# Windowed attention layers on eight cores: the mix of probabilities and values turned over, the softmax division ahead of it, and a new order on every engine

## What was changed

The mix has the values (64 x 64) stationary and the turned probabilities (64 x 32) moving, and gives features by tokens, head 0 of a pair in partitions 0 to 63 and head 1 in 64 to 127: the form that the projection wants. `turn_att` (8 transposes a step) and `attention` (3 multiplications on VectorE) go. The division by the sums moves ahead of the probabilities' transposes, as `normalise_probs` (2 multiplications on VectorE, in SBUF). The mix is cut into two halves of four pairs, each with a bank of its own. The projection goes to free columns of the bank `ffn_gate`. The order of the pieces is new on TensorE, ScalarE, VectorE and GpSimd, and some waits name other semaphores. The counts of all other matmuls, copies and DMAs stay.

```diff
...
 
         span = lambda at: ((slice(0, 64), slice(at, at + P)), (slice(64, P), slice(at + 1, at + 1 + P)))
         cut = lambda a, j: a[:, j * BANK:(j + 1) * BANK].rearrange("p (h d) -> p h d", d=HALF)
-        first, last = -2, STEPS + 1
+        first, last = -5, STEPS + 1
         block = ctx.enter_context(nc.Block())
 
         @block.sync
...
                     return
                 pe.wait_ge(scaled[K], 2 * m + 2)
                 if m >= 1:
-                    pe.wait_ge(att_out, 3 * m - 2 + 2 * j)
+                    pe.wait_ge(aT_out, 2 * m - 1 + j)
                 turn(K, j)
 
             def turn_q(m, j):
...
                     return
                 pe.wait_ge(scaled[Q], 2 * m + 2)
                 if m >= 1:
-                    if j == 1:
-                        pe.wait_ge(aT_out, 2 * m)
-                    else:
-                        pe.wait_ge(x1_out, 2 * m)
+                    pe.wait_ge(p_out, 2 * m - 1 + j)
                 turn(Q, j)
 
             def project_v(m, h):
...
             def turn_probs(m, j):
                 if not exists(m):
                     return
-                pe.wait_ge(exped, 2 * m + 2)
+                pe.wait_ge(normed, 2 * m + j + 1)
                 for q in range(4 * j, 4 * j + 4):
                     tp = pe.transpose(ring[j][:, q % 4 * P:q % 4 * P + P],
                                       probs[:, q, :, :].rearrange("p h k -> p (h k)"), shared.ident[:])
                 tp.then_inc(p_turned, 1)
 
-            def mix(m):
-                if not exists(m):
-                    return
-                pe.wait_ge(p_out, 2 * m + 2)
-                pe.wait_ge(v_out[0], 16 * values_by(m))
-
-                pe.matmul(ring[2][:, 0:1], shared.identb[:], mask8[:, 0, 0:1], start=True, stop=True, skip_group_check=True)
-                pe.wait_ge(v_out[1], 16 * values_by(m))
-                for q in range(PAIRS):
+            def mix(m, j):
+
+                if not exists(m):
+                    return
+                pe.wait_ge(p_out, 2 * m + j + 1)
+                if j == 0:
+                    pe.wait_ge(v_out[0], 16 * values_by(m))
+
+                    pe.matmul(ring[2][:, 0:1], shared.identb[:], mask8[:, 0, 0:1], start=True, stop=True, skip_group_check=True)
+                    pe.wait_ge(v_out[1], 16 * values_by(m))
+                for q in range(4 * j, 4 * j + 4):
                     for g in range(TILES):
                         for h in range(2):
-                            mm = pe.matmul(ring[2 + h][WIN * g:WIN * g + WIN, q * DH:q * DH + DH],
+                            mm = pe.matmul(tokens(ring[2 + j], h)[:, q % 4 * P + WIN * g:q % 4 * P + WIN * g + WIN],
+                                           tokens(val, h)[:, g, q * DH:q * DH + DH],
                                            tokens(pT, h)[:, q, WIN * g:WIN * g + WIN],
-                                           tokens(val, h)[:, g, q * DH:q * DH + DH],
                                            start=True, stop=True, skip_group_check=True)
-                            if q == PAIRS - 1 and g == TILES - 1:
-                                mm.then_inc(mixed, 1)
-
-            def turn_att(m, j):
-                if not exists(m):
-                    return
-                pe.wait_ge(att_out, 3 * m + 2 + j)
-                for q in range(4 * j, 4 * j + 4):
-                    tp = pe.transpose(ring[j][:, q % 4 * P:q % 4 * P + P],
-                                      att[:, q, :, :].rearrange("p h v -> p (h v)"), shared.ident[:])
-                tp.then_inc(a_turned, 1)
+                mm.then_inc(mixed, 1)
 
             def project_out(m):
                 if not exists(m):
...
                 l = layer_of(m)
                 pe.wait_ge(shared.o_in[l % 2], 16 * loads_of(l))
                 pe.wait_ge(aT_out, 2 * m + 1)
+                if m >= 1:
+                    pe.wait_ge(gelued, len(CHUNKS) * m)
+                    pe.wait_ge(x1_out, 2 * m)
                 for q in range(PAIRS):
                     if q == PAIRS // 2:
                         pe.wait_ge(aT_out, 2 * m + 2)
-                    mm = pe.matmul(ring[0][:, 0:P], w_o[:, l % 2, q, :], aT[:, q, :], start=(q == 0), stop=(q == PAIRS - 1))
+                    mm = pe.matmul(ffn_gate[:, ATT], w_o[:, l % 2, q, :], aT[:, q, :], start=(q == 0), stop=(q == PAIRS - 1))
                 mm.then_inc(projected, 1)
 
             def ffn_turn(m):
...
                 score(n)
                 project_v(n, 1)
                 ffn_turn_back(n - 1)
-                project(n + 1, Q, 1)
+                project(n + 2, K, 0)
+                project(n + 2, K, 1)
                 ffn_up(n - 1, ffn_gate, GATED, gates)
-                project(n + 2, K, 0)
+                project(n + 2, Q, 0)
+                ffn_up(n - 1, ffn_x, 0, vals)
+                project(n + 2, Q, 1)
                 turn_probs(n, 0)
                 turn_probs(n, 1)
-                ffn_up(n - 1, ffn_x, 0, vals)
-                mix(n)
-                project(n + 2, K, 1)
+                mix(n, 0)
+                turn_q(n + 1, 1)
+                mix(n, 1)
+                ffn_down(n - 1)
+                turn_q(n + 1, 0)
                 turn_k(n + 1, 0)
-                turn_att(n, 0)
+                project_out(n)
                 turn_k(n + 1, 1)
-                turn_att(n, 1)
-                ffn_down(n - 1)
-                project_out(n)
-                turn_q(n + 1, 1)
-                project(n + 2, Q, 0)
-                turn_q(n + 1, 0)
+                project_v(n + 1, 0)
                 ffn_turn(n)
-                project_v(n + 1, 0)
 
         @block.scalar
         def _(eng):
...
                     return
                 if m >= 1:
                     eng.wait_ge(projected, m)
-                eng.wait_ge(a_turned, 2 * m + j + 1)
-                eng.copy(aT[:, 4 * j:4 * j + 4, :].rearrange("p q t -> p (q t)"), ring[j][:]).then_inc(aT_out, 1)
+                eng.wait_ge(mixed, 2 * m + j + 1)
+                eng.copy(aT[:, 4 * j:4 * j + 4, :].rearrange("p q t -> p (q t)"), ring[2 + j][:]).then_inc(aT_out, 1)
 
             def affine(m):
                 if not exists(m):
...
             eng.wait_ge(x0_in, 2)
             eng.wait_ge(const_in, 48)
             for n in range(first, last):
-                attention_out(n - 1, 0)
-                attention_out(n - 1, 1)
-                keys_out(n, 0)
-                square(n + 1, K, 1)
-                keys_out(n, 1)
-                queries_out(n, 1)
-                queries_out(n, 0)
-                square(n + 1, Q, 0)
-                values_out(n, 0)
-                values_out(n, 1)
-                affine(n - 1)
-                exp(n, 0)
-                square(n + 1, Q, 1)
-                exp(n, 1)
-                probs_out(n, 0)
-                probs_out(n, 1)
-                gelu(n - 1)
-                square(n + 2, K, 0)
+                attention_out(n, 1)
+                queries_out(n + 1, 1)
+                queries_out(n + 1, 0)
+                keys_out(n + 1, 0)
+                keys_out(n + 1, 1)
+                values_out(n + 1, 0)
+                values_out(n + 1, 1)
+                affine(n)
+                exp(n + 1, 0)
+                square(n + 3, K, 0)
+                exp(n + 1, 1)
+                square(n + 3, K, 1)
+                gelu(n)
+                probs_out(n + 1, 0)
+                probs_out(n + 1, 1)
+                square(n + 3, Q, 0)
+                attention_out(n + 1, 0)
+                square(n + 3, Q, 1)
 
         @block.vector
         def _(dve):
...
                 if m >= 1 and h == 0:
                     dve.wait_ge(shifted, 2 * m)
                     dve.wait_ge(p_turned, 2 * m)
-                    dve.wait_ge(summed, 2 * m)
                 dve.wait_ge(scores, 2 * m + h + 1)
                 dve.tensor_reduce(top[:, h, :], heads(ring[h][:]), AX.X, ALU.max).then_inc(topped, 1)
                 dve.wait_ge(topped, 2 * m + h + 1)
...
                                   top[:, h, :].unsqueeze(2).to_broadcast([P, PAIRS, 2 * WIN]),
                                   ALU.subtract).then_inc(shifted, 1)
 
-            def sums(m):
-                if not exists(m):
-                    return
-                if m >= 1:
+            def sums(m, h):
+                if not exists(m):
+                    return
+                if m >= 1 and h == 0:
                     dve.wait_ge(inverted, m)
-                for h in range(2):
-                    dve.wait_ge(exped, 2 * m + h + 1)
-                    dve.tensor_reduce(total[:, h, :], probs[:, :, h, :], AX.X, ALU.add).then_inc(summed, 1)
+                dve.wait_ge(exped, 2 * m + h + 1)
+                dve.tensor_reduce(total[:, :, h], probs[:, :, h, :], AX.X, ALU.add).then_inc(summed, 1)
+
+            def reciprocal_sums(m):
+                if not exists(m):
+                    return
                 dve.wait_ge(summed, 2 * m + 2)
```

(88 more changed lines are left out.)

## The program it belongs to

```python
DIM, DEPTH, HEADS, DIM_HEAD, WINDOW, QK_SCALE = 128, 6, 16, 64, 32, 8.0

def local_attention(q, k, v):
    ...
    sim = jnp.einsum('bhwie,bhwje->bhwij', bq, bk2) * QK_SCALE
    sim = jnp.where(mask, -jnp.finfo(sim.dtype).max, sim)
    attn = jax.nn.softmax(sim, -1)
    out = jnp.einsum('bhwij,bhwje->bhwie', attn, bv2)
    return out.reshape(b, h, n, d)

def attn_layer(x, Wqkv, qs, ksc, Wo):
    ...                      # q and k: l2norm, gains, rotary tables
    out = local_attention(q, k, v)
    out = out.transpose(0, 2, 1, 3).reshape(b, n, INNER)
    return out @ Wo

def ffn_layer(x, g, bln, W1, b1, W2, b2):
    ...                      # layer norm of x gives xn
    hg = xn @ W1 + b1
    a, gate = jnp.split(hg, 2, -1)
    return a * jax.nn.gelu(gate, approximate=False) @ W2 + b2

for i in range(DEPTH):
    x = attn_layer(shift_tokens(x), Wqkv[i], q_scale[i], k_scale[i], Wo[i]) + x
    x = ffn_layer(shift_tokens(x), ln_g[i], ln_b[i], W1[i], b1[i], W2[i], b2[i]) + x
```

## Where the time went without the edit

| | |
|---|---|
| time, median of 3 runs | 800.66 us (799.96 to 804.49) |
| the profiled execution's own time | 795.39 us |
| its span (slowest core; the eight lie between 776.8 and 793.6) | 793.6 us |
| TensorE busy (matmul) | 652.8 us, 82% |
| VectorE busy | 565.7 us, 71% |
| ScalarE busy | 410.5 us, 52% |
| GpSimd busy | 413.0 us, 52% |
| granted TensorE clock of the eight cores, mean | 0.902 to 0.928 |

### Its profile

The page is one execution under the profiler, slowest core; times in us unless marked ns, Lnnn a source line. Parts: engine busy times, 40 slices in busy tenths (PEclk is TensorE's granted clock), DMA queues, the critical chain, the costliest instruction groups (busy, mean ns, idle before and its releaser), DMA issues.

```text
span 793.6 us, 22018 instructions; the slowest of 8 cores (776.8 to 793.6 us)
## 1 busy us (share of the span) xinstructions
PE 652.8 (82%) x8880; PEld 411.2 (52%) x8880; DVE 565.7 (71%) x1240; ACT 410.5 (52%) x864; POOL 413.0 (52%) x317
## 2 busy tenths in 40 slices
PE   2743868999999665998888999799889889899885
PEld 1411323555565322666666666566666656666564
DVE  5799532365655555778886898789788888788863
ACT  2422632245435223456664675566566656566664
POOL 1143000000000079777986897688787887787740
PEclk9975885599988967999998999999999999999997
DMA  8800000000000011222234221422152125122220
GB/s 272 273 0 0 1 3 0 1 1 1 1 1 0 25 50 47 55 54 55 58 77 147 65 66 48 169 62 55 51 191 57 50 58 189 43 65 65 53 73 17
DMA packets 24581, 49.64 MB, mean 63 GB/s; under 512 B 4832, under 2 KB 8928, under 8 KB 23584
## 3 DMA queue, kind: packets, MB, share of 16 engines
q1 hardware_dynamic: 23520, 47.18, 20.1%
q10 hardware_dynamic: 960, 1.06, 0.5%
HBM read 22.92 MB, written 0.26 MB: 29 GB/s over the span
## 4 chain that ended last, share of the span: by engine, by line
PE 31%; SPq 12%; DMA 9%; issue 6%; ACT 3%; POOL 2%; DVE 2%; POOLq 0%; ACTq 0%; DVEq 0%
DMA lay_val<-lay_v_tok 9%; SPq L1088 8%; PE lay_qk L1118 6%; PE lay_ring L1123 6%; PE lay_ring L1219 5%; PE lay_ring L1194 5%; SPq L1086 3%; PE lay_ring L1206 3%; PE lay_ffn_x L1256 2%; PE lay_ring L1151 2%; ACT lay_v_tok L1325 2%; SPq L1084 1%; PE lay_ring L1167 1%; ACT lay_sq L1296 1%; POOL lay_rn L1590 1%
## 5 line engine op out<-in xcount | busy, mean ns | idle before, releaser
L1599 POOL TENSOR_TENSOR lay_qka<-lay_qkc,lay_qks 128x512 f32<-128x512 f32 x96 | 119.9, 1270 | 66.9 <-DVE lay_qks L1431 66.6
L1590 POOL TENSOR_TENSOR lay_rn<-lay_n2c,all_minus_half 128x16 f32<-128x16 f32 x48 | 139.5, 2906 | 3.8 <-DVE lay_n2c L1418 3.3
L1118 PE MATMUL lay_qk<-all_w_qkv,all_x 128*128 128x512 f32 x192 | 111.2, 667 | 2.7 <-DVE lay_qks L1431 1.5
L1610 POOL TENSOR_TENSOR lay_qkr<-lay_qka,lay_rn 128x512 f32<-128x512 f32 x96 | 98.6, 1048 | 3.8
L1431 DVE TENSOR_TENSOR lay_qkc<-lay_qk,lay_cos 128x512 f32<-128x512 f32 x96 | 66.1, 688 | 29.9 <-ACT lay_sq L1296 25.8
L115 POOL TENSOR_TENSOR lay_ln_rstd<-lay_ln_vareps,all_minus_half 128x4 f32<-128x4 f32 x1 | 1.0, 1007 | 158.1 <-DVE lay_ln_vareps L109 158.1
L1123 PEld LDWEIGHTS lay_ring<-all_ident,lay_qkr 128*128 128x128 f32 x384 | 45.5, 147 | 53.4 <-issue 42.0
L1123 PE MATMUL lay_ring<-all_ident,lay_qkr 128*128 128x128 f32 x384 | 61.2, 284 | 12.0 <-POOL lay_qkr L1610 9.9
L1194 PE MATMUL lay_ring<-lay_val,lay_pT 64*32 64x64 f32 x3072 | 38.0, 239 | 34.2 <-DMA lay_val<-lay_v_tok 34.2
L1431 DVE TENSOR_TENSOR lay_qks<-lay_qk,lay_sin 128x512 f32<-128x512 f32 x96 | 65.2, 679 | 0.0
L1331 ACT ACT_TABLE_LOAD x48 | 61.6, 1283 | 0.9
(11 more groups left out here) (211 smaller groups left out, 1388.0 us busy)
## 6 DMA issues: line engine op xcount, KB each, us to landing
lay_val<-lay_v_tok SPq DMA_DIRECT2D x144, 128.0 KB, 2.5
all_w_qkv<-w_qkv SPq DMA_DIRECT2D x6, 1536.0 KB, 8.3
lay_val<-lay_v_tok SPq DMA_DIRECT2D x94, 64.0 KB, 2.1
all_w_o<-w_o SPq DMA_DIRECT2D x6, 512.0 KB, 9.1
all_w_heads<-w_heads SPq DMA_DIRECT2D x1, 2048.0 KB, 12.4
all_w<-w SPq DMA_DIRECT2D x6, 341.0 KB, 7.9
all_w<-w SPq DMA_DIRECT2D x6, 192.0 KB, 9.4
rwkv_w_kvr<-w_kvr SPq DMA_DIRECT2D x1, 768.0 KB, 11.0
```

Of the source, the lines that this page charges most:

```text
L1118: pe.matmul(qk_ps[j][:], x0[:, at:at + P], w_qkv[:, l % 2, c0:c0 + BANK], start=True, stop=True).then_inc(proj[w], 1)
L1590: pool.tensor_tensor(rn[:, w, :], n2c[:, w, :], shared.minus_half[:, 0:HEADS], ALU.pow).then_inc(rnorm[w], 1)
L1599: pool.tensor_tensor(half(qka[:, w, :], j), half(qkc[:, w, :], j), half(qks[:, w, :], j), ALU.add).then_inc(rotated[w], 1)
L1610: pool.tensor_tensor(heads(qkr[:, w, :])[:, :, j * HALF:(j + 1) * HALF], cut(qka[:, w, :], j), rn[:, w, :].unsqueeze(2).to_broadcast([P, H ...
```

## Forecast, written ahead of the run

VectorE's loop was to bind: 16.3 us busy plus waits of 0.7 and 1.9, 18.9 us a step against 19.67. That saves 0.8 us times 24, about 19 us, giving 782 us, between 765 and 803.

## On the chip

New time over old: 1.071, so slower.

| | before | after |
|---|---|---|
| median time | 800.95 us (799.96 to 804.49) | 861.24 us (853.81 to 871.52) |
| ratio | | 1.071, 95% interval 1.063 to 1.079 |
| the profiled execution's own time | 795.39 us | 853.81 us |
| span of its slowest core | 793.6 us | 852.0 us |
| granted TensorE clock, means of the eight cores | 0.902 to 0.928 | 0.898 to 0.928 |

The account below looks back on a forecast made before the run.

Parts of the forecast that it names:

- between nothing and its 38.0 us again: Mix on TensorE: same count of matmuls with a wider stationary tile, extra cost from nothing to 38.0 us.
- TensorE's slack: TensorE's spare time in a step, up to the 18.9 us of VectorE's loop, where most extra mix time would lie.
- the loop then goes from scores to projection: Slower side: mix doubles (1.6 us a step), scores-to-projection path becomes the loop, about 20 us a step, 808 us; slower 0.15.
- The price of the division: Division on VectorE, ahead of the probabilities' transposes: two 128x512 multiplications a step, 0.69 us each, 33 us in all.
- VectorE's 16.3 us and 2.6 us of waits: VectorE's loop in a step: 16.3 us busy, 0.7 waiting on GpSimd's reciprocal deviation, 1.9 between dependent pieces; 18.9 us.
- The transposes: TensorE, between mix and projection: 8 transposes a step removed, 29.3 us of busy time or 1.2 us a step.
- the wait of 34.2 us for the values' DMA: TensorE idle ahead of the mix, 1.4 us a step; query and key projections placed there would hide the DMA.
- filling the pipeline: Time outside the regular steps of the six layers: filling and draining taken as unchanged.

## Looking back

### Why the prediction was wrong

**The main cause: the mix on two tiles of the array.** The prediction let the mix cost between nothing and its 38.0 us again, most of it in TensorE's slack, and put nothing for it into its sum. This is the step that failed. The mix costs 69.9 us more (107.9 against 38.0 us of busy time; at full clock 4.1 us a step against 1.5), and it isn't hidden: both its halves, 1.99 and 1.98 us, lie on the path that closes the loop.
- With the old operands alone put back into the changed kernel (over four places) it took 1.024 of the kernel before and not 1.071, and its steps 20.37 us and not 22.17.
- With the new shape alone put into the kernel before, that one took 907.2 us against 795. With the same shapes but the results spread over four places it took 813.1 us, the mix falling from 134.7 to 56.7 us. Part of the 94 us between these two is the clock, which was low in most steps of the run with two places; at full clock a mix took 3.9 and 2.1 us.

Counting the places that the output partitions name would have given that; the prediction counted only the columns of the operand. Its remark that the loop then goes from scores to projection is what the chain of waits shows.

**The price of the division left out GpSimd.** The prediction took 0.69 us for a 128x512 multiplication from one whose source lay in PSUM. With both tensors in SBUF the two parts took 1.22 us each on average, and together 1.8 to 3.1 us in the 23 steps in which GpSimd was at work. In the last step, when GpSimd has finished, they took 1.29 us together, which is the forecast's price. So the size was right and the meeting with GpSimd was missing. The timeline of the changed kernel, a step near the middle and the last:

```profile
640.62 4.96 POOL L1603 TENSOR_TENSOR lay_qkr<-lay_qka,lay_rn 128x512 f32<-128x512 f32 x4
...
642.51 2.17 DVE L1460 TENSOR_TENSOR lay_probs<-lay_probs,lay_rtotal 128x512 f32<-128x512 f32 x2
```

```profile
824.51 1.29 DVE L1460 TENSOR_TENSOR lay_probs<-lay_probs,lay_rtotal 128x512 f32<-128x512 f32 x2
```

So the division waits for GpSimd's instructions, and they for it (1181 ns with it, 1049 when it was cut to eight elements). The Trainium skill's page SBUF — State Buffer, in the section Who interferes with whom, says that a VectorE instruction with two SBUF inputs contends with a GpSimd instruction that reads SBUF; the trace agrees, with 2.17 against 1.29 us. Cut to eight elements, the division gave back 3.3 points of the 7.1. With it cut and the mix's old operands put back the kernel took 0.988 of the one before.

**VectorE's busy time was taken for the loop.** The prediction summed VectorE's 16.3 us and 2.6 us of waits, for which it had no row, to 18.9 us a step, with TensorE's work beside it. In the changed kernel the loop is VectorE's part and then TensorE's: 8.7 us from the maxima to the divided probabilities, 12.3 us from their transposes to the next scores, 20.95 us. The division used to stand outside such a path, on the mixed values; moved ahead of the transposes it lengthens the first part, as the wider mix does the second. With the mix's old operands (57.0 us, within what the prediction allowed) and the division cut to eight elements (0.67 us each, the price that it assumed) the steps were 19.48 us apart, not 18.9: from 340 to 700 us VectorE was busy 82% of the time, 16.0 us a step, and idle for 3.5 and not 2.6.

**What held, and what came in its place.** The transposes are gone (29.3 us of busy time), the wait of 34.2 us for the values' DMA ahead of the mix is gone, and filling the pipeline took as long as before. But TensorE isn't idle for less: it now waits 31.6 us for VectorE ahead of the projections of queries and keys (1.5 before) and 24.1 us for the division. Its idle time over the whole execution is 141.6 us against 140.8, and its busy time grew by 57.6 us of the 58.4 that the span grew. With the division cut and the mix on four places, 1.2% was gained over the kernel before; with both costs wholly away it may be more, which wasn't measured.

**The clock is not the cause.** In the changed kernel TensorE got 0.57 of its clock in a stretch of 12 us in which it had no idle time, and half a mix took 3.56 us there against 1.98. But the kernel before has stretches at the lower clock too, and the mean clock of the cores is hardly other (0.898 to 0.928 against 0.902 to 0.928). Over the eight cores the steps that ran wholly at full clock took 21.38 us on average against 19.06, and all steps 21.85 against 19.54: 2.3 us in both comparisons. Whether the unbroken work brings the low clock on wasn't tried.

### What to carry to other kernels

When small matmuls change their operands' roles, count the places of the array that they use, by rows of the stationary operand and by output partitions, before the instructions: at equal count and nearly equal length of one instruction (228 and 239 ns), two places took 2.8 times as long as eight. Before an elementwise operation is moved, ask which memory each source will be in and which engine works at that moment, and on which side of the closed loop it comes to lie. Sum the loop along the chain of waits; an engine that is busy for 83% of the time (VectorE in the layers of the kernel before) can still be one half of a loop and not all of it.

### What the runs showed of the hardware

- Matmuls of one shape (64x64 stationary, 64x32 moving, fp32), 64 a mix, each two instructions: spread over two places of the array 1.99 + 1.98 us at full clock, over four about 2.1 us. The instructions go in rounds of one per place, each starting some 7 ns after the one before it; a round takes 58 ns on two places and 58 ns on four, and 107 ns on either at the lower clock.
- Results of both heads in one PSUM bank (on different partitions) or in a bank for each made no difference that the runs show: 55.9 and 56.7 us of mix over four places, with the operands' roles also exchanged between the two.
- A VectorE multiplication of only 128x8, both sources in SBUF, took 173 and 167 ns in the last step, with GpSimd idle, and up to 1092 ns beside GpSimd's multiplications of about 1049. One of 128x512 took 694 and 685 ns with GpSimd idle, and up to 1747 beside it.
- The kernel before with the mix on two places had the lowest clock of all, means of 0.843 to 0.875. It took 14% more time: over the eight cores 4.6 us a step, of which 1.7 are there in the steps at full clock. Why its clock is lower than that of the changed kernel, with the same mix, is open.
